# ScalarE makes the mask's casts, a buffer is zeroed later, and five engine orders are laid anew

**Profile.** How to read it: one execution, slowest core, us unless ns; L and a number is a source line. 1 busy time by engine, 2 the same in 40 slices (tenths; PEclk the granted TensorE clock), 3 DMA queues, 4 the chain that set the end, 5 groups by cost and what they waited for, 6 DMA issues and landing times.

```text
span 149.7 us, 3458 instructions; the slowest of 8 cores (143.6 to 149.7 us)
## 1 busy us (share of the span) xinstructions
PE 115.0 (77%) x953; PEld 92.4 (62%) x953; DVE 104.6 (70%) x319; ACT 63.2 (42%) x147; POOL 83.7 (56%) x112
## 2 busy tenths in 40 slices
PE   0596555983998998899979999999987948986000
PEld 0355322662787885689858888889875937576000
DVE  4928978461989976394886585986794578467971
ACT  3072002327020776355753755728596243314010
POOL 7999822617900886308386234585588774436051
PEclk9999997799699999999999999999999995599755
DMA  3994000043230015000240000000000001000002
GB/s 92 225 316 177 8 0 2 4 109 114 70 128 4 13 31 180 8 7 0 67 152 0 4 4 0 11 2 0 4 4 0 0 7 37 0 0 15 25 0 72
DMA packets 5941, 7.09 MB, mean 47 GB/s; under 512 B 417, under 2 KB 4769, under 8 KB 5922
## 3 DMA queue, kind: packets, MB, share of 16 engines
q1 hardware_dynamic: 5778, 6.77, 15.3%
q10 hardware_dynamic: 144, 0.10, 0.4%
HBM read 3.07 MB, written 0.52 MB: 24 GB/s over the span
## 4 chain that ended last, share of the span: by engine, by line
PE 48%; DVE 18%; DMA 13%; issue 11%; POOL 2%; ACT 2%; SPq 1%; DVEq 1%; POOLq 1%; ACTq 0%
DMA qk_st<-hl 11%; PE bank L731 6%; PE bank L603 4%; PE bank L662 4%; PE bank L598 3%; DVE mx L1337 3%; PE bank L646 3%; DMA pack<-params 3%; PE bank L641 3%; PE bank L595 2%; PE bank L484 2%; PE bank L703 2%; DVE x_in L1448 2%; PE bank L729 2%; PE bank L565 2%
## 5 line engine op out<-in xcount | busy, mean ns | idle before, releaser
L1337 DVE TENSOR_REDUCE mx<-bank 128x2 f32<-128x512 f32 (+1 forms) x48 | 31.2, 680 | 8.4 <-PE bank L598 5.0
L1009 ACT ACTIVATE shared<-bank 128x512 f32<-128x512 f32 x48 | 27.5, 594 | 17.2 <-PE bank L641 9.1
L1771 POOL TENSOR_SCALAR_AFFINE_SELECT shared<-shared 128x1024 f32<-128x1024 f32 x16 | 17.5, 1092 | 16.4 <-ACT shared L1009 16.4
L1752 POOL TENSOR_SCALAR ve<-mv 128x2 f32<-128x2 f32 x16 | 3.5, 217 | 29.5 <-DVE mv L1260 29.4
L731 PE MATMUL bank<-w_hl,x_hl 128*128 128x256 f32 x96 | 17.0, 297 | 0.0
L603 PE MATMUL bank<-qk_st 126*128 126x256 f32 x64 | 14.9, 320 | 0.1
L731 PEld LDWEIGHTS bank<-w_hl,x_hl 128*128 128x128 f32 x96 | 14.9, 206 | 0.0
L641 PE MATMUL bank<-qk_st 128*128 128x256 f32 x64 | 14.5, 316 | 0.0
L1754 POOL TENSOR_TENSOR rs<-ve,half_neg 128x2 f32<-128x2 f32 x16 | 11.5, 717 | 2.4
L598 PE MATMUL bank<-qk_st 126*128 126x128 f32 x64 | 12.5, 320 | 0.0
L662 PE MATMUL bank<-shared,v_aug 128*32 128x256 f32 x128 | 10.5, 391 | 0.5 <-POOL shared L1771 0.5
(11 more groups left out here) (145 smaller groups left out, 262.9 us busy)
## 6 DMA issues: line engine op xcount, KB each, us to landing
qk_st<-hl SPq DMA_DIRECT2D x12, 256.0 KB
pack<-params SPq DMA_DIRECT2D x1, 780.0 KB, 12.1
pack<-params SPq DMA_DIRECT2D x1, 705.0 KB, 10.4
shared<-xt SPq DMA_DIRECT2D x2, 256.0 KB, 3.8
x_in<-x SPq DMA_DIRECT2D x2, 256.0 KB, 9.7
out<-u_lin SPq DMA_DIRECT2D x4, 128.0 KB, 1.8
pack<-params SPq DMA_DIRECT2D x1, 385.0 KB, 6.2
qk_st<-m_hl SPq DMA_DIRECT2D x16, 8.0 KB
```

Of the source, the lines that this page charges most:

```text
L1009: run(dst, src, ACT.Exp, scale=SCALE).then_inc(b_used.sem, 1)
L1337: vec.tensor_reduce(dst, query_bank(b, slot)[:, :].rearrange("p (g x) -> p g x", g=heads), AX.X, ALU.max).then_inc(a_used.sem, 1)
L1771: gp.affine_select(out=blocks, in_=blocks, compare_op=ALU.is_ge, fill=0.0, base=0, pattern=[[0, 2 * G], [1, P]], channel_multiplier=-1).th ...
```

**Timings so far.**

| what | value |
|---|---|
| time, median of 3 | 151.43 us |
| time of the profiled execution | 151.26 us |
| its span, slowest core (core 3) | 149.7 us |
| spans of cores 0 to 7 | 146.8, 146.1, 143.6, 149.7, 147.5, 148.9, 148.7, 146.0 us |
| granted TensorE clock, median of each die | 0.938, 0.938 |
| TensorE (PE) busy | 115.0 us, 77% |
| VectorE (DVE) busy | 104.6 us, 70% |
| GpSimd (POOL) busy | 83.7 us, 56% |
| ScalarE (ACT) busy | 63.2 us, 42% |

**Task.**

```python
x = _layernorm(x + _L0_attn_ref(x, W_q, W_k, W_v, W_o))      # causal linear attention, phi = elu + 1
# _L0_ffn_ref:
q_in = _apply_rope(xh, sin, cos).reshape(B, S, E)            # 16 heads of 8
q, k, v = q_in @ Wq.T + bq, q_in @ Wk.T + bk, x @ Wv.T + bv
scores = where(causal, q k^T * scale, -inf)
attn_out = (softmax(scores) @ v) @ out_proj_w.T + out_proj_b
x1 = _layer_norm(x + attn_out, ln1_w, ln1_b)
gates = softmax(x1 @ gate_w.T + gate_b)                      # the two largest are kept
moe_out = sum of the two chosen experts' (x1 @ expert_w.T + expert_b) * gate
x = _layernorm(x + _layer_norm(x1 + moe_out, ln2_w, ln2_b))
```

**Patch.** The two casts of the mask move from VectorE's `mask` to a new `mask` of ScalarE. GpSimd zeroes the query half of the second buffer (`query_constants(1)`) behind the second batch's rotation, and the key half of the third (`key_constants(2)`) behind the third batch's. The warming step, which had zero products, goes, and with it VectorE's zeroing of `above_b`. The inputs are loaded ahead of the constants, and the rotation tables and the mask (`section(2)`) last. The orders of all five queues are changed in many more places.

```diff
             features(1)
+            inputs(0)
+            inputs(1)
             section(1)
-            inputs(0)
+            section(3)
             section(2)
-            inputs(1)
-            section(3)
...
             lin_output(0)
-            lin_keys(1)
             lin_scores(1)
             first_warm(9)
-            value_bias_turned()
             inputs(0)
             first_warm(2)
+            value_bias_turned()
+            lin_keys(1)
             queries_keys(0)
...
             b_unit(0, 0, 0)
             b_unit(0, 0, 1)
+            a_unit(1, 1, 1)
             inputs(2)
-            a_unit(1, 1, 1)
+            b_unit(0, 0, 2)
+            b_unit(0, 1, 0)
             a_unit(1, 1, 2)
-            b_unit(0, 0, 2)
             queries_keys(2)
...
+            def mask():
+                act.wait_ge(loaded[1].sem, loaded[1].at(0))
+                run(ident_b[:, :], ident, ACT.Copy)
+                act.wait_ge(loaded[2].sem, loaded[2].at(0))
+                run(above_b[:, :].rearrange("p (g x) -> p g x", g=G),
+                    cut["above"].unsqueeze(1).to_broadcast([P, G, P]), ACT.Copy).then_inc(above_set.sem, 1)
...
             lin_v(0)
+            keys_by_token(0)
             feature_parts(1)
+            lin_o(0)
+            mask()
             lin_v(1)
-            keys_by_token(0)
-            lin_o(0)
-            value_bias()
             inputs(0)
...
             def constants():
-                vec.memset(above_b[:, :], 0.0).then_inc(warm_set.sem, 1)
                 vec.memset(ones_r[:, :].bitcast(F32), 1.0).then_inc(consts_set.sem, 1)
...
-            def mask():
-                dve.wait_ge(loaded[1].sem, loaded[1].at(0))
-                vec.tensor_copy(ident_b[:, :], ident)
-                dve.wait_ge(loaded[2].sem, loaded[2].at(0))
-                dve.wait_ge(p2qk_ready.sem, p2qk_ready.at(0))
-                vec.tensor_copy(above_b[:, :].rearrange("p (g x) -> p g x", g=G),
-                                cut["above"].unsqueeze(1).to_broadcast([P, G, P])).then_inc(above_set.sem, 1)
...
             feature_map(1)
-            mask()
             denominators(0)
             key_sums(1)
+            denominator_terms(1)
             lin_residual(0)
             statistics0(0)
             moments0(0)
             lin_residual(1)
+            statistics0(1)
             norm0(0)
+            moments0(1)
             rotary(0)
...
             maxima(1, 3)
             maxima(1, 4)
+            moments0(3)
+            norm0(3)
+            low_parts(2)
             maxima(1, 5)
-            norm0(3)
             maxima(1, 6)
-            low_parts(2)
             maxima(1, 7)
...
             key_constants(0)
             key_constants(1)
-            query_constants(1)
             value_constants()
-            key_constants(2)
             root0(0)
             root0(1)
             rotary(1)
+            query_constants(1)
             root0(2)
+            with_biases(0)
             rotary(2)
+            key_constants(2)
             query_constants(2)
             root0(3)
-            with_biases(0)
             causal(0, 0)
```

More of the change, by code:

```diff
@@ L59 @@
 NPE = E // 2
-WARM = 0
 PACK = {}
@@ L429, in _ @@
             features(1)
+            inputs(0)
+            inputs(1)
             section(1)
-            inputs(0)
+            section(3)
             section(2)
-            inputs(1)
-            section(3)
             stack_rows(0)
+            stack_rows(1)
             expert_bias()
-            stack_rows(1)
             maxima_rows(0, 0)
@@ L457, in _ @@
             mm = nc.tensor.matmul
[L459 to L462, removed]
             def first_warm(n):
@@ L733, in experts @@
                 last.then_inc(ex_ready.sem, 1)
-            warm_up()
             lin_projections(0)
@@ L753, in _ @@
             inputs(1)
+            queries_keys(1)
             first_warm(5)
-            queries_keys(1)
             a_unit(0, 0, 0)
@@ L764, in _ @@
             a_unit(0, 2, 1)
+            maxima_turned(0, 0)
             a_unit(0, 2, 2)
-            maxima_turned(0, 0)
             a_unit(0, 3, 0)
@@ L776, in _ @@
             b_unit(0, 0, 1)
+            a_unit(1, 1, 1)
             inputs(2)
-            a_unit(1, 1, 1)
+            b_unit(0, 0, 2)
+            b_unit(0, 1, 0)
             a_unit(1, 1, 2)
-            b_unit(0, 0, 2)
             queries_keys(2)
-            b_unit(0, 1, 0)
+            b_unit(0, 1, 1)
+            b_unit(0, 1, 2)
             a_unit(1, 2, 0)
-            b_unit(0, 1, 1)
-            a_unit(1, 2, 1)
-            b_unit(0, 1, 2)
             weighted(0, 0)
             b_unit(0, 2, 0)
+            b_unit(0, 2, 1)
+            values(2)
+            a_unit(1, 2, 1)
+            b_unit(0, 2, 2)
             a_unit(1, 2, 2)
-            values(2)
+            maxima_turned(1, 0)
+            b_unit(0, 3, 0)
+            weighted(0, 1)
             a_unit(1, 3, 0)
-            b_unit(0, 2, 1)
-            b_unit(0, 2, 2)
-            maxima_turned(1, 0)
+            b_unit(0, 3, 1)
             a_unit(1, 3, 1)
-            weighted(0, 1)
-            b_unit(0, 3, 0)
             a_unit(1, 3, 2)
-            b_unit(0, 3, 1)
+            b_unit(0, 3, 2)
+            weighted(0, 2)
+            maxima_turned(1, 1)
             a_unit(2, 0, 0)
-            b_unit(0, 3, 2)
+            b_unit(1, 0, 0)
             a_unit(2, 0, 1)
[L803 to L807, removed]
             b_unit(1, 0, 1)
@@ L810, in _ @@
             b_unit(1, 0, 2)
-            a_unit(2, 1, 1)
[L812 to L817, removed]
+            b_unit(1, 1, 0)
+            a_unit(2, 0, 2)
+            a_unit(2, 1, 0)
+            inputs(3)
+            by_token(0, 0)
+            by_token(0, 1)
+            a_unit(2, 1, 1)
             queries_keys(3)
-            a_unit(2, 2, 1)
+            b_unit(1, 1, 1)
+            b_unit(1, 1, 2)
             context_turned(0)
-            b_unit(1, 1, 1)
-            a_unit(2, 2, 2)
-            b_unit(1, 1, 2)
             weighted(1, 0)
             b_unit(1, 2, 0)
+            a_unit(2, 1, 2)
             values(3)
+            b_unit(1, 2, 1)
             output(0)
-            b_unit(1, 2, 1)
             b_unit(1, 2, 2)
             maxima_turned(2, 0)
+            a_unit(2, 2, 0)
+            a_unit(2, 2, 1)
+            weighted(1, 1)
+            b_unit(1, 3, 0)
+            b_unit(1, 3, 1)
+            a_unit(2, 2, 2)
             a_unit(2, 3, 0)
+            b_unit(1, 3, 2)
             a_unit(2, 3, 1)
-            b_unit(1, 3, 0)
             a_unit(2, 3, 2)
-            weighted(1, 1)
-            b_unit(1, 3, 1)
             a_unit(3, 0, 0)
+            weighted(1, 2)
             a_unit(3, 0, 1)
-            b_unit(1, 3, 2)
-            weighted(1, 2)
+            b_unit(2, 0, 0)
             maxima_turned(2, 1)
+            b_unit(2, 0, 1)
+            x1_turned(0)
             a_unit(3, 0, 2)
-            b_unit(2, 0, 0)
-            x1_turned(0)
-            b_unit(2, 0, 1)
             a_unit(3, 1, 0)
@@ L850, in _ @@
             logits(0)
-            a_unit(3, 1, 1)
             b_unit(2, 1, 1)
@@ L854, in _ @@
             by_token(1, 1)
+            b_unit(2, 1, 2)
+            a_unit(3, 1, 1)
+            weighted(2, 0)
+            context_turned(1)
+            b_unit(2, 2, 0)
+            b_unit(2, 2, 1)
             a_unit(3, 1, 2)
[L856 to L859, removed]
             experts(0, 0)
+            output(1)
+            a_unit(3, 2, 0)
+            a_unit(3, 2, 1)
+            maxima_turned(3, 0)
+            experts(0, 1)
             b_unit(2, 2, 2)
-            a_unit(3, 2, 0)
-            context_turned(1)
             b_unit(2, 3, 0)
             weighted(2, 1)
-            output(1)
+            experts(0, 2)
             b_unit(2, 3, 1)
-            maxima_turned(3, 0)
-            a_unit(3, 2, 1)
             b_unit(2, 3, 2)
-            experts(0, 1)
             a_unit(3, 2, 2)
+            a_unit(3, 3, 0)
+            experts(0, 3)
+            a_unit(3, 3, 1)
+            a_unit(3, 3, 2)
+            x1_turned(1)
             weighted(2, 2)
-            a_unit(3, 3, 0)
-            experts(0, 2)
-            a_unit(3, 3, 1)
             weighted(2, 3)
-            x1_turned(1)
-            a_unit(3, 3, 2)
+            maxima_turned(3, 1)
             b_unit(3, 0, 0)
-            experts(0, 3)
+            b_unit(3, 0, 1)
             logits(1)
-            maxima_turned(3, 1)
-            b_unit(3, 0, 1)
+            b_unit(3, 0, 2)
+            b_unit(3, 1, 0)
             by_token(2, 0)
-            b_unit(3, 0, 2)
             by_token(2, 1)
-            b_unit(3, 1, 0)
+            b_unit(3, 1, 1)
+            b_unit(3, 1, 2)
             experts(1, 0)
-            b_unit(3, 1, 1)
             context_turned(2)
-            b_unit(3, 1, 2)
             weighted(3, 0)
@@ L895, in _ @@
             b_unit(3, 2, 0)
+            b_unit(3, 2, 1)
+            weighted(3, 1)
```

(177 more changed lines are left out.)

1 line of the change is left out of this document (removed).

**Estimate beforehand.** TensorE, busy 17.35 of 18 us from 37 to 55 us, was taken as nearly full behind a delayed start. 151.4 - 3.5 + 0.5 + 0.5 = 148.9, less about 0.5, gave 148.4 us, range 146.6 to 150.2.

**Outcome.** Change in run time: -2.7%.

The changed kernel takes 148.09 us (median of 5 executions, 146.78 to 148.96) against 151.43 us. The ratio is 0.9733, with a 95% interval of 0.9671 to 0.9795; the two medians alone give 0.978. Some executions of most kernels here are disturbed, at a lower TensorE clock and some per cent longer (so are two of the four of the first experiment, 152.76 and 153.35 us), and the ratios leave them out.

The account below looks back on a forecast made before the run.

Parts of the forecast that it names:

- The casts stand until the zeroing ends: Start, core 3: VectorE's two mask casts end only when GpSimd's 3.52 us zeroing does, taking 3.55 and 3.68 us.
- Core 2 as a control: Start: on core 2 the large cast began at 14.17, took 0.42 us; first residual 3.7 us earlier than core 3's.
- The zeroing moves behind the second batch's rotation: GpSimd's order: the query and key buffer's zeroing moves behind that rotation, so none is left beside the start.
- 3.5 us off the path to the first scores: Start: taking the two casts off VectorE and moving the zeroing saves 3.5 us ahead of the first scores.
- 0.5 us given back by the loads and one statistics step: Start: rotation tables loaded last and one more statistics step in the norm sequence cost 0.5 us.
- ScalarE idle and the second half's projections behind the casts: Start: ScalarE, with 6.48 us idle, can take the casts; only the second half's projections wait behind it.
- VectorE waits about 1 us for the fourth batch's root: Score stage: the fourth batch's moments and norm become adjacent, so VectorE waits about 1 us for GpSimd, partly hidden.
- the rival by which VectorE would stand 3 to 4 us there: Score stage: third batch's low parts, two maxima earlier, hold VectorE 3 to 4 us; time 152.0 us; slower given 0.09.
- The other orders: plus or minus 1 us: All queues: the remaining order changes were put at plus or minus 1 us.
- 0.5 us of smaller waits: Late in the kernel: fewer small waits save about 0.5 us.
- What is saved at the start shifts the rest: Whole kernel: the start is a pure delay before a nearly full TensorE, so time saved there should shift all that follows.

Follow-up runs that it names:

- the first experiment: Kernel before with only GpSimd's zeroing of the third buffer's key half moved behind the third rotation; 147.31 and 148.86 us, besides the two disturbed executions.

**Why the prediction was nearly right, and where its steps missed.**

The main cause of the measured gain (3.3 us by the medians) is that GpSimd's 3.52 us zeroing of the third buffer no longer runs from 14.5 to 18 us in front of the first scores. With that zeroing and the casts changed and all else as before, the kernel took 148.43 us, 1.7% less (ratio 0.983, 0.969 to 0.997); with the zeroing alone moved, 147.31 and 148.86 us. The new orders, alone worth 1.1 us (150.25 us without the rest), add 3.0 us on top of that, to 145.45 us, when the loads keep their old order; and the new order of the loads gives 2.6 us of it back, to 148.09. These are differences of medians, and the intervals of the ratios to the kernel before reach 0.9 to 2.1 us to either side.

- *The casts stand until the zeroing ends.* Right. With only the zeroing moved, VectorE's casts took 0.34 and 0.47 us on core 0, where in the kernel before they had taken 3.55 and 3.68 on core 3; with the zeroing and the casts put back into the new orders, 2.89 and 3.02. This case's trace agrees: before, the cast that began at 14.17 on core 2, ahead of the zeroing, took 0.42 us, and the one at 14.65 on core 3, inside it, 3.68; ScalarE's casts inside the zeroing took 0.30 and 0.62.

- *Core 2 as a control.* The prediction compared core 3 with core 2, where the casts were done ahead of the zeroing and the first residual came 3.7 us earlier. It is not a clean control. Core 2's residual was early, but GpSimd, still zeroing, could begin the root of the norm only at 18.18 us there, and its first scores were 3.0 us earlier than core 3's, not 3.7. The zeroing held VectorE's casts on five cores and GpSimd's own next step on the three others. With ScalarE's casts and the old zeroing the root began at 17.94 to 18.05 us on all eight cores; with the zeroing moved, at 17.3 (median). That is one reason why moving the zeroing gained 4.4 us up to the first scores and moving the casts only 2.4; the other is TensorE's clock, which fell to one half ahead of the first scores on two cores with the zeroing moved and on seven with the casts moved, and costs about 1 us where it falls (12.4 us in place of 11.3 from the rotated first batch to the first scores).

- *The zeroing moves behind the second batch's rotation.* Misread. The one that collided is the key half of the third buffer, and it moves behind the third rotation; a query half of another buffer moves behind the second. Nothing in the sum hung on it.

- *3.5 us off the path to the first scores, 0.5 us given back by the loads and one statistics step.* The first term was about right (3.8 us with the zeroing and the casts changed alone, 36.4 to 32.7). The second is the step that failed: the loads give back 1.5 us up to the first scores (34.0 against 32.5 us with the old order of the loads) and 2.6 us of the time. The reason was also the wrong one. The rotation tables, last of all, landed at 16.0 to 17.3 us and were wanted at 20.4 to 22.3. Two others waited. On seven of eight cores the first causal mask waited for constants that landed at 11.8 to 13.3 us instead of 7.8 to 8.9, since 512 KB of inputs now go ahead. And ScalarE's cast of the score mask waited for its load, which comes together with those tables; the second pair's values stand behind it in ScalarE's order, and the warming products behind those in TensorE's. The prediction had seen ScalarE idle and the second half's projections behind the casts, and put nothing in the sum for them. In the changed kernel the first of the two sets the start on six cores, where TensorE takes the rotated first batch 0.15 us after it is ready; on cores 5 and 6 the second holds them 0.4 and 0.2 us longer.

- *VectorE waits about 1 us for the fourth batch's root.* Right in kind and size. The timeline of VectorE in the changed kernel, core 5:

```profile
46.65 0.23 DVE L1251 BATCH_NORM_AGGREGATE mv<-st 128x2 f32<-128x6 f32 x2
48.22 1.28 DVE L1262 TENSOR_SCALAR xh<-u_lin,mv,rs 128x128 f32<-128x128 f32 x2 [1.34 <-POOL rs L1744]
49.51 0.88 DVE L1314 SCALAR_TENSOR_TENSOR hl<-bank,pack,hl 128x256 fp32r<-128x256 f32 x2
```

  It stands 1.34 us, and the second dozen of maxima takes 13.4 us, 0.4 more than before. The low parts of the third batch (49.51) follow at once: the rival by which VectorE would stand 3 to 4 us there, and the kernel end at 152.0, did not come about.

- *The other orders: plus or minus 1 us, and 0.5 us of smaller waits.* Too small. The third and fourth dozens of maxima take 2.9 us less than before (17.8 and 21.1 against 19.5 and 22.2), and about as much less (17.6 and 21.1) with the casts, the zeroings and the loads put back. Before, TensorE waited 2.4 us for the DMA of the later batches' rows between 37 and 110 us on core 3; in the changed kernel, from 35 to 107 us, the only such wait is the 1.11 us ahead of the first scores (core 5). In return the stages behind are longer: the last exponential ends 13.5 us behind the last maximum (12.2 before), and the stretch from the fourth batch's first norm to the end takes 20.8 us (20.0).

- *What is saved at the start shifts the rest.* Only partly, in the old orders. With the zeroing alone moved, 4.4 us at the first scores became 3.2 at the end of the span, with a granted clock of one half (1.2 GHz) for 3.4 to 6.8 us in the first score stage on five of eight cores. In the four kernels with the old score order the first dozen of maxima took over 9.3 us on 19 of 32 cores; in the four with the new order on none. That order puts five warming products behind the second batch's queries instead of ahead of them, and TensorE stood 1.11 us ahead of the first scores on core 5 in place of 2.25 on core 3 of the kernel before. That these products keep the clock up is argued from this; they were not tried alone.

That the predicted 148.4 us lies only 0.3 from the 148.09 measured is luck, because errors cancelled: the start gave 3.0 us of time, not 3.5; the loads cost 2.6 us, not 0.5; and the orders, put at nothing in the sum (0.5 given back, 0.5 won), gave 3.0.

**What to carry to other kernels.**

When a small operation is as long as another engine's large one and ends with it, ask what the two share, and compare cores on which it began on either side of the large one; then look at what else stands in the large one's own queue, since moving the blocker can bring more than moving its victim (first scores 2.0 us earlier here, though the two times are not told apart). When loads are put in a new order, write down for each the time at which it lands and the first instruction that wants it: a load's place is set by its earliest user, here two small casts and a mask, not by the table that gives it its name. And a gain at the start is worth what the stages behind let through: 3.8 us at the first scores brought 3.0 us of time in the old orders, 4.6 us brought 4.8 in the new ones.

**What the runs showed that was not expected.**

- GpSimd's zeroing delayed not only VectorE but GpSimd's own next step. With the casts on ScalarE the root still began at 17.94 to 18.05 us on all eight cores, on core 6 2.1 us after its moments were ready.
- In the new orders the granted clock fell to one half once more, at 111 to 113 us, on six of eight cores of the changed kernel, for 3.4 us or 6.8 us (core 5, from 105.8 to 124 us: 0.81 of full speed). From the last exponential to the fourth batch's first norm those cores took 14.8 or 16.4 us, the two others 13.5; the two cores at 16.4 have the longest spans, 145.7 and 146.5 us. TensorE stood 1.28 us for the parts of the third batch's first norm just ahead of it on core 5. Since the slowest core is the time, this can set the last 1 to 3 us. With the old order of the loads the clock fell there on two cores only, at 109 us, and these have the longest spans too (143.5 and 143.9 us), so a part of the 2.6 us may lie here and not at the start. What decides which cores fall was not found.
